# A transformer layer with routed experts: two routed groups of 9 and 7 batches in place of three of 6, 6 and 4

## The edit

Groups of 9 and 7 batches have 43 and 35 tiles, 78 in place of 85. Group 0 is routed in pieces in iterations 11 to 14 (before: all of it in iteration 14, and group 1 in 15), in buffers of its own, and its 36 scatters are issued from iteration 14 on: 11, 8 and 4 in iterations 14, 15 and 16, and the last 13 after iteration 17. Group 1 is routed behind attention, partly between the tiles. Two shared chunks run ahead of the tiles (before three) and six behind them; three chunks are combined among the tiles (before five).

```diff
-GB = (6, 6, 4)
+GB = (9, 7)
-SH1 = 3
-EARLY = 5
+SH1 = 2
+EARLY = 3
+        spare = sb("spare", [P, 4 * GTX * NE + 2 * (GTX + LEAD) * NE])
...
-        ROUTE_AT = {NB - 2: 0, NB - 1: 1}
+        ROUTE_AT = 12
...
-                if NB - 1 <= i <= NB:
-                    if i == NB - 1:
-                        scatter_ready(0)
-                    for n in range(8) if i == NB - 1 else range(8, 12):
+                if i == NB - 2:
+                    scatter_ready(0)
+                    for n in range(0, 11):
+                        scatter(0, n)
+                if i == NB - 1:
+                    for n in range(11, 19):
+                        scatter(0, n)
+                if i == NB:
+                    for n in range(19, 23):
                         scatter(0, n)
...
-            for n in range(12, 2 * GT[0]):
+            for n in range(23, 2 * GT[0]):
                 scatter(0, n)
...
                 reduce(1)
...
-                if routing is not None:
-                    route_top(routing)
-                if routing == 0:
-                    route_weights(routing)
...
+                if i == ROUTE_AT - 1:
+                    route_gates(0)
+                    route_best(0, 0)
+                if i == ROUTE_AT:
+                    route_weights(0)
+                if i == ROUTE_AT + 1:
+                    route_sums(0, range(2, TURNS[0]))
+                if i == ROUTE_AT + 2:
+                    route_owners(0)
                 reduce(2); reduce(3)
...
                 reduce(5); reduce(6); reduce(7)
+                if i == ROUTE_AT - 1:
+                    route_first_best(0, 0)
+                if i == ROUTE_AT + 1:
+                    route_filled(0)
                 reduce(8); reduce(9)
+                if i == ROUTE_AT + 1:
+                    route_starts(0)
                 reduce(10); reduce(11)
+                if i == ROUTE_AT - 1:
+                    route_best(0, 1)
...
-            COMBINE_AT = ([SLOT0[1] + 14 + 7 * c + 2 * k for c in range(GT[0] // CT) for k in range(2)]
-                          + [SLOT0[2] + 14 + 5 * c + 2 * k for c in range(EARLY - GT[0] // CT) for k in range(2)])
+            COMBINE_AT = [SLOT0[1] + 12 + 7 * c + 2 * k for c in range(EARLY) for k in range(2)]
...
+            route_gates(1)
+            route_best(1, 0)
+            route_first_best(1, 0)
             shared(0)
-            route_top(2)
+            route_best(1, 1)
+            route_first_best(1, 1)
+            route_both(1)
             shared(1)
...
-            pe.wait_ge(rv_ok, 2)
             shared_up(0)
```

More of the change, by code:

```diff
@@ L30 @@
 GTX = max(GT)
+LEAD = 1 << (GTX - 1).bit_length() - 1
 SLOTS = tuple(2 * t + NE - 1 for t in GT)
@@ L126, in layer_kernel, with narrow @@
         ut_flat = UT[:, :, :].rearrange("p g t -> p (g t)")
-        temps = rcs[:, :, :, :].rearrange("p c n t -> p (c n t)")
-        LEAD = NE
         def route_buffers(g):
             n, big = GT[g], GTX * NE
-            tiles_ = [temps[:, k * big:k * big + n * NE].rearrange("p (t e) -> p t e", t=n) for k in range(5)]
+            tiles_ = [spare[:, k * big:k * big + n * NE].rearrange("p (t e) -> p t e", t=n) for k in range(4)]
             size = (LEAD + GTX) * NE
-            scans = [temps[:, 5 * big + k * size:5 * big + k * size + (LEAD + n) * NE]
+            scans = [spare[:, 4 * big + k * size:4 * big + k * size + (LEAD + n) * NE]
                      .rearrange("p (t e) -> p t e", t=LEAD + n) for k in range(2)]
             return tiles_, scans
+        kept_flat = XN2[:, :, :].rearrange("p t d -> p (t d)")
         def wide(g):
-            return vx_flat[:, TT * H * 32:2 * TT * H * 32] if g < 2 else ut_flat
+            return kept_flat[:, (NT - 4) * D:(NT - 1) * D] if g == 0 else ut_flat[:, 0:3 * D]
+        def narrow(g):
+            return kept_flat[:, (NT - 1) * D:NT * D] if g == 0 else ut_flat[:, 3 * D:4 * D]
         ps = ctx.enter_context(nc.psum_tensor("ps", [P, 8, 512], F32))
@@ L231, in layer_kernel @@
         xz_v = [a.rearrange("(p j) d -> p (j d)", p=P) for a in xs]
-        ZERO_PARTS = [(g, SLOTS[g] * n // m, SLOTS[g] * (n + 1) // m) for g, m in ((0, 4), (1, 4), (2, 3)) for n in range(m)]
+        ZERO_PARTS = [(g, SLOTS[g] * n // m, SLOTS[g] * (n + 1) // m) for g, m in enumerate(-(-n // 8) for n in SLOTS) for n in range(m)]
         ZERO_AT = {1: ZERO_PARTS[0:3], 2: ZERO_PARTS[3:6], 9: ZERO_PARTS[6:9], 10: ZERO_PARTS[9:11]}
-        ROUTE_AT = {NB - 2: 0, NB - 1: 1}
-        ROUTE_BANK = (PM, SA)
+        ROUTE_AT = 12
         def tiles(b):
@@ L558, in second_apply @@
                     t = i - 2
+                    if t == NB - 2:
+                        act.wait_ge(eid_ok, 1)
                     norm_apply(t, X[:, tiles(t), :], XN2[:, tiles(t), :], rstd2, nbias2, rs2, xn2_ok)
@@ L684, in step, with rows_of, route_gates @@
                 dve.wait_ge(rt, steps[0])
-            def route_top(g):
-                n, rows = GT[g], slice(GT0[g], GT0[g] + GT[g])
-                (gate, hot_0, hot_1, sel, _), (_, scan_b) = route_buffers(g)
+            def rows_of(g):
+                return slice(GT0[g], GT0[g] + GT[g])
+            def route_gates(g):
+                gate = route_buffers(g)[0][0]
                 dve.wait_ge(ge_ok, sum(GB[:g + 1]))
-                step(dve.tensor_scalar(gate, GE[:, rows, :], 1.0, None, ALU.add))
+                step(dve.tensor_scalar(gate, GE[:, rows_of(g), :], 1.0, None, ALU.add))
@@ L692, in route_top, with choice_buffers @@
                 step(dve.reciprocal(gate, gate))
-                late_first = later.broadcast_to([P, n, NE])
+            def choice_buffers(g, k):
+                n = GT[g]
+                tiles_, (_, scan_b) = route_buffers(g)
                 spot = scan_b.rearrange("p t e -> p (t e)")[:, 0:n].rearrange("p (t o) -> p t o", o=1)
[L695 to L702, removed]
+                return tiles_[0], tiles_[1 + k], later.broadcast_to([P, n, NE]), spot
@@ new lines, in route_best, with route_first_best @@
+            def route_best(g, k):
+                n = GT[g]
+                gate, hot, late_first, _ = choice_buffers(g, k)
+                step(dve.tensor_reduce(GW[:, rows_of(g), k], gate, op=ALU.max, axis=AX.X))
+                step(dve.tensor_tensor(hot, gate, GW[:, rows_of(g), k:k + 1].broadcast_to([P, n, NE]), op=ALU.is_equal))
+                step(dve.tensor_tensor(hot, hot, late_first, op=ALU.mult))
+            def route_first_best(g, k):
+                n = GT[g]
+                gate, hot, late_first, spot = choice_buffers(g, k)
+                step(dve.tensor_reduce(spot[:, :, 0], hot, op=ALU.max, axis=AX.X))
+                step(dve.tensor_tensor(hot, late_first, spot.broadcast_to([P, n, NE]), op=ALU.is_equal))
+                if k == 0:
+                    step(dve.scalar_tensor_tensor(gate, hot, -2.0, gate, op0=ALU.mult, op1=ALU.add))
@@ L703, in route_top, with route_both @@
+            def route_both(g):
+                _, hot_0, hot_1, sel = route_buffers(g)[0]
                 dve.tensor_tensor(sel, hot_0, hot_1, op=ALU.add).then_inc(sel_ok, 1)
             def route_weights(g):
-                n, rows = GT[g], slice(GT0[g], GT0[g] + GT[g])
+                n, rows = GT[g], rows_of(g)
                 _, (_, scan_b) = route_buffers(g)
@@ L717, in route_counts @@
                 n = GT[g]
-                (_, _, _, _, pos), (scan_a, scan_b) = route_buffers(g)
+                (_, _, _, pos), (scan_a, scan_b) = route_buffers(g)
                 dve.memset(scan_a[:, 0:LEAD, :], 0.0)
@@ L725, in route_counts, with route_sums, route_filled @@
                 dve.wait_ge(rv_ok, g + 1)
-                a, b = scan_a, scan_b
-                for k in range((n - 1).bit_length()):
-                    by = 1 << k
+            def route_sums(g, turns):
+                n = GT[g]
+                _, scans = route_buffers(g)
+                for k in turns:
+                    by, a, b = 1 << k, scans[k % 2], scans[1 - k % 2]
                     step(dve.tensor_tensor(b[:, LEAD:, :], a[:, LEAD:, :], a[:, LEAD - by:LEAD + n - by, :], op=ALU.add))
-                    a, b = b, a
+            TURNS = tuple((n - 1).bit_length() for n in GT)
             def slot_buffers(g):
-                n, w = GT[g], wide(g)
+                n, w = GT[g], narrow(g)
                 _, scans = route_buffers(g)
[L736 to L740, removed]
+                turns = TURNS[g] % 2
+                spot = w[:, 32:32 + 2 * n].rearrange("p (t k) -> p t k", k=2)
+                return scans[turns], scans[1 - turns], w[:, 0:3 * NE // 2], w[:, 16:16 + 3 * NE // 2], spot
+            def route_filled(g):
                 n = GT[g]
-                scan_a, scan_b, tiles_a, tiles_b, _ = slot_buffers(g)
+                scan_a, _, tiles_a, tiles_b, _ = slot_buffers(g)
                 filled = wide(g)[:, 0:NE * n].rearrange("p (e k) -> p e k", e=NE)
@@ L751, in route_starts, with route_places @@
```

(91 more changed lines are left out.)

## The program it belongs to

```python
x = x + attention(layernorm(x))            # x: 16 batches x 256 tokens x 128, 16 heads of 8, rope
xf = layernorm(x)                          # 4096 tokens
gates = sigmoid(xf @ Wg)                   # 8 experts
vals, idx = top_k(gates, 2)
w = scatter(vals / vals.sum(-1), idx)
shared = silu(xf @ Ws1) * (xf @ Ws3) @ Ws2                    # 128 -> 256 -> 128
h = silu(einsum("td,edf->tef", xf, We1)) * einsum("td,edf->tef", xf, We3)
routed = einsum("tef,efd,te->td", h, We2, w)
out = x + (shared + routed) / 3
```

## The kernel as it stood

| what | value |
|---|---|
| time, median of three runs | 517.59 us (517.04 to 517.91) |
| the profiled execution: time, span | 517.29 us, 515.5 us |
| PE busy | 476.6 us, 92% |
| DVE busy | 374.8 us, 73% |
| POOL busy | 346.2 us, 67% |
| ACT busy | 300.4 us, 58% |
| indirect scatters (L373) on POOL | 64, 986 ns each |
| indirect gathers (L389) on POOL | 64, 990 ns each |

### Its profile

One profiled execution on the slowest core, in us unless ns is written; L12 is line 12 of the kernel. 1 busy time (PEld: TensorE's weight loads), 2 busy tenths in 40 slices (PEclk: granted clock), 3 DMA queues, 4 the chain that ended last, 5 costly groups with the idle time before them and its releaser, 6 DMA issues. The chain is left out here.

```text
span 515.5 us, 11910 instructions
## 1 busy us (share of the span) xinstructions
PE 476.6 (92%) x3711; PEld 376.1 (73%) x3711; DVE 374.8 (73%) x919; ACT 300.4 (58%) x738; POOL 346.2 (67%) x567
## 2 busy tenths in 40 slices
PE   4589999999999999999999699598999999999994
PEld 3346777777777777777777466357999999999663
DVE  5388688888888788887888888246766568767446
ACT  2115668767776886787687468333555555555310
POOL 4695887688678767777885406777777277067771
PEclk9659999999999999999999899789999999999998
DMA  5442154323223322634232001113444455344532
GB/s 156 100 105 53 41 173 139 91 64 96 58 70 75 94 60 59 208 95 125 65 71 52 18 2 40 40 53 97 132 143 134 123 139 141 91 133 124 153 94 76
DMA packets 55917, 48.73 MB, mean 95 GB/s; under 512 B 7345, under 2 KB 50481, under 8 KB 55857
## 3 DMA queue, kind: packets, MB, share of 16 engines
q1 hardware_dynamic: 51760, 39.58, 28.4%
q0 software_dynamic: 4096, 8.40, 5.6%
HBM read 16.36 MB, written 17.43 MB: 66 GB/s over the span
## 5 line engine op out<-in xcount | busy, mean ns | idle before, releaser
L795 DVE TENSOR_REDUCE MX<-ps 128x2 f32<-128x512 f32 x256 | 169.4, 686 | 48.1 <-PE ps L1075 45.8
L513 ACT ACTIVATE PR<-ps 128x512 f32<-128x512 f32 x256 | 147.6, 601 | 65.1 <-PE ps L1093 63.5
L1075 PE MATMUL ps<-KZ,QK 96*128 96x512 f32 x256 | 119.3, 472 | 12.5 <-DVE MX L795 7.9
L1093 PE MATMUL ps<-QK,KZ 128*128 128x256 f32 x512 | 114.2, 307 | 0.5 <-ACT PR L513 0.4
L1093 PEld LDWEIGHTS ps<-QK,KZ 128*128 128x128 f32 x512 | 91.1, 191 | 29.9 <-issue 18.1
L389 POOL DMA_INDIRECT PR<-ys,SLOT x64 | 63.3, 990 | 42.8 <-DMA ys<-late 23.3
L1337 PE MATMUL ps<-tok,VX 128*128 128x128 f32 x680 | 90.0, 275 | 2.1 <-DVE VX L988 2.0
L420 POOL TENSOR_SCALAR KZ<-QK,cst 128x256 fp32r<-128x256 f32 x192 | 89.4, 488 | 0.0
L1337 PEld LDWEIGHTS ps<-tok,VX 128*128 128x128 f32 x680 | 82.6, 192 | 2.8 <-DVE VX L988 2.8
L373 POOL DMA_INDIRECT xs<-XN,SLOT x64 | 63.1, 986 | 19.5 <-issue 19.5
L1044 PE MATMUL ps<-PR,VX 128*32 128x256 f32 x1024 | 74.2, 385 | 1.3 <-ACT PR L513 0.9
(11 more groups left out here) (118 smaller groups left out, 636.6 us busy)
## 6 DMA issues: line engine op xcount, KB each, us to landing
QK<-HL SPq DMA_DIRECT2D x192, 64.0 KB, 2.0
HL<-xs SPq DMA_DIRECT2D x27, 192.0 KB
ys<-late SPq DMA_DIRECT2D x27, 192.0 KB
xs<-XF SPq DMA_DIRECT2D x8, 512.0 KB, 3.5
up_raw<-in_w_up SPq DMA_DIRECT2D x9, 256.0 KB, 2.9
out<-X SPq DMA_DIRECT2D x8, 256.0 KB, 2.9
QK<-QK SPq DMA_DIRECT2D x16, 96.0 KB, 2.2
xs<-XF SPq DMA_DIRECT2D x3, 448.0 KB, 3.9
```

Source lines behind the costliest of these rows:

```text
L513: act.activation(PR[:, h % 8, :, :], ps[:, SB + (pb + h) % 3, :].rearrange("p (a t) -> p a t", a=TT), ACT.Exp, scale=SCALE).then_inc(ex_ok, 1)
L795: dve.tensor_reduce(MX[:, qt, 2 * hp:2 * hp + 2], ps[:, SA + u % 2, :].rearrange("p (h k) -> p h k", h=2), op=ALU.max, axis=AX.X).then_inc ...
L1075: mm(ps[:, SA + u % 2, :], QK[0:KA, pa, 0, g, qt * P:(qt + 1) * P], KZ[0:KA, pa, g, j:j + 2, :], start=True, stop=True).then_inc(sa_ok, 1)
L1093: last = mm(ps[:, SB + (pb + h) % 3, kt * S:(kt + 1) * S], KZ[:, pb, g, j, kt * P:(kt + 1) * P], QK[:, pb, 0, g, :], start=True, stop=True)
```

## On the chip

Run time went up by 1.0%.

The changed kernel takes 523.43 us (median of four runs, 521.81 to 524.01) against 517.75 us; the ratio is 1.0104, 95% interval 1.0077 to 1.0132. The profiled execution takes 523.21 us with a span of 521.4 us, 5.9 us more than before.

The account below looks back on a forecast made before the run. TensorE bounds attention and tiles, GpSimd's gathers the end: tiles start about 3 us and end about 14 us earlier, the tail gives much back, span near 512.5 us against 515.5 us; predicted 514.0 us, range 510.0 to 518.0 us.

Parts of the forecast that it names:

- Seven tiles fewer and one group boundary less: In the TensorE-bound tiles: seven fewer save 10.1 us, all on the path; one boundary with its load wait saves about 1 us.
- The tail set by GpSimd: Behind the tiles: 28 gathers instead of 16, one per 1.25 us, set the end near 512.5 us of span.
- its four terms: Tail behind the tiles: gathers 35 us, landing some 2 us, last combine 2.3 us, store 2.7 us.
- the sixth shared chunk: Behind the tiles: six shared chunks in place of five, 5.2 us each; GpSimd, not TensorE, sets the end.
- step 3: Attention iterations: routing in pieces removes 7 us of TensorE waits and delays around iteration 14, and costs 3 us.
- The reason given: Attention iterations: the longest piece, gates and first maximum, some 2.5 us, stalls TensorE as maxima have two banks; 3 us allowed.
- The start of the tiles: Between attention and tiles: the tiles start about 3 us earlier and end about 14 us earlier.
- one scatter more behind the last root: Ahead of the first tile: it waits for group 0's scatters, 13 behind the last root instead of 12, 1.25 us more.
- The strongest way to the other side: Routing stalls and late scatters start tiles 2 us later, gathers end about 519 us; slower by over 0.2% had chance 0.14.

## Afterwards

### Why the prediction was wrong

The forecast was 514.0 us, with a range of 510 to 518 us and faster as the likely outcome; measured were 523.43 us against 517.75 us. The sum had four steps.

1. Seven tiles fewer and one group boundary less: 11.1 us forecast. Right: from the first tile to the first gather of the last group the kernel takes 10.85 us less.

2. The tail set by GpSimd, because the last group has 28 gathers instead of 16 and one leaves every 1.25 us. Right: from the first of those gathers to the end it takes 42.8 us where some 41.5 us were forecast (its four terms add up to 42.0), and 30.4 us before. VectorE waits 6.06 us for the last of them (about 5 us forecast), and the store behind took 3.9 us instead of 2.7 us. With 12 gathers left out that wait is gone and the kernel takes 515.6 us. This tail, +12.4 us, eats the whole gain of the tiles; the sixth shared chunk costs nothing beside it, as moving it ahead of the tiles showed: the wait for gathers only grew to 10.8 us.

3. The step that failed: routing in pieces was to remove 7 us of waits and to cost 3 us, so that attention would end 4 us earlier. Iterations 11 to 17 take 1.28 us more, 5.3 us off the forecast. The gain was too large in the forecast: iteration 14 became 3.24 us shorter, and iterations 15 to 17 0.18 us together. The delay had been there: in a kernel with part of iteration 11's routing moved to iteration 12, whose iteration 14 ran at the full clock, TensorE was busy 15.88 us in it, so of the 22.91 us before some 7 us were delay, an estimate. But the slot numbers and the tile owners still fall there. TensorE is idle for 2.3 of the 19.67 us, with waits of 0.94 and 1.23 us for VectorE, and the granted clock was 0.50 from 298 to 301 us; the rest, about 1.5 us more of busy time, goes with that clock. And the price was too small: iterations 11 to 13 lost 4.70 us where 3 us were allowed.

   The reason given, that the longest piece overruns the two banks of maxima, does not explain it: with the same operations one by one behind each maximum, iteration 11 still took 21.04 us (21.47 us in pieces, 17.83 us before). VectorE has 3.0 us idle in an iteration, and in iteration 11 it was busy 5.7 us more; about 2 us of this found room, and the rest lengthened the iteration in either cut. The part of it moved to iteration 12 brought nothing, since 12 had routing of its own: 11 fell by 1.24 us, 12 rose by 1.97 us.

4. The start of the tiles: 3 us earlier was forecast, with one scatter more behind the last root as a price of 1.25 us. It came 4.4 us later: 5.3 us of this error are step 3, 1.4 us lie ahead of any routing, within the spread of single traces, and 0.7 us follow attention. The price itself was right: from the end of attention to the last scatter it took 10.95 us before and takes 12.20 us. What was left out is what else goes on there. With one shared chunk less ahead of the tiles, TensorE is ready 11.4 us after the end of attention (17.1 us before), and finds the rows not there: it waits 5.59 us for the load behind the last 13 scatters, and the clock that falls in the wait makes the next chunk's matmuls 3.62 us long instead of 1.95 us. GpSimd had been idle for 4.85 us ahead of the last root, with the slots long known.

So the main cause of the slowdown: the routed phase is now bounded by GpSimd's indirect DMAs at both ends, and attention, which was to end 4 us earlier, ends no earlier (its iterations 11 to 17 take 1.28 us more). The 28 gathers behind the tiles give back the 10.85 us that fewer tiles bring (+12.4 us), and the 13 scatters left for the end of attention hold the first tile, so that nothing is gained in front: its matmuls start 4.4 us later. That the order of the scatters decides the sign is shown: with four of the 13 issued ahead of the last root and nothing else changed, the wait fell to 0.49 us, the gathers started 6.4 us sooner, and the kernel took 516.5 us, 0.45% less than the kernel before instead of 1.0% more. The strongest way to the other side that the prediction named was this one, late scatters and costly pieces; it put the tiles 2 us later, and they came 4.4 us later.

On the clock, the Trainium skill, "TensorE: Matmul & The Clock Gate" (section "What's actually happening"), says that the array's clock is halved when it has been idle and let go by activity. The rows agree: 3.62 us behind the wait of 5.59 us, at a granted clock of 0.50; 1.95 us at 1.00 with the wait at 0.49 us (four scatters moved) or 0.21 us (a third chunk ahead of the tiles). Short waits did not decide it alike: the clock fell behind 0.94 and 1.23 us in iteration 14 of the changed kernel, and stayed up behind 1.35 and 1.23 us in the kernel with routing moved to iteration 12.

### What to carry to other kernels

A phase that starts behind a queue of indirect DMAs and ends with another has two serial ends: count both at the issue interval of one (here 1.25 us), and ask of every idle microsecond of the issuing engine whether an issue fits into it. Larger groups save padding but lengthen the last group's gathers; once those set the end, work taken off TensorE's tail is worth nothing. Work spread into a pipeline's iterations is free at most up to the idle time of its engine in each iteration (here some 2 of 3.0 us could be used), and cutting it into single operations bought 0.4 us of 3.6 us. A stall that is only made shorter can keep what it drags behind it: after two waits near 1 us the clock still fell.

### What the runs showed of the hardware

Some VectorE operations with two SBUF inputs stretched beside GpSimd's. In the changed kernel's iteration 11, timeline of DVE and then of POOL:

```profile
241.96 1.43 DVE L726 TENSOR_TENSOR spare<-cst,spare 128x144 f32<-128x144 f32 x1
```

```profile
241.93 1.29 POOL L413 TENSOR_TENSOR HL<-rcs,HL 128x512 fp32r<-128x512 f32 x1 [0.74 <-ACT HL L530]
```

It ends 0.17 us behind GpSimd's, which had started 0.03 us ahead. In the run with single operations the same operation took 0.44 us and 0.66 us. It started there 0.28 us and 0.49 us ahead of the end of a GpSimd TENSOR_TENSOR, and again ended 0.16 and 0.17 us behind it. The Trainium skill, "SBUF — State Buffer" (section "Who interferes with whom"), says that a VectorE instruction with two SBUF inputs contends with a GpSimd instruction that reads SBUF; these rows agree. It was not isolated by a run.

The last store took longer behind a wait: from the end of the last combine to the end of the span 3.9 us in the changed kernel (517.53 to 521.4 us), 3.8 us with four scatters moved and 3.9 us with a third chunk ahead, where that combine also waited for gathers; 2.7 us before and 2.8 us with the twelve gathers left out, where the combines followed each other without a wait. What lengthens it was not tried.
